# First attention on one core: TensorE's extra work of a pair before the next batch's maxima scores, and VectorE's bias ahead of two pairs' maxima

## The chip, the cores and the metric

The kernel runs on one core of one Trainium2 chip. Its time is in device microseconds (us); a comparison takes the median of several runs. The engines are TensorE (PE, with its weight loads PEld), VectorE (DVE), ScalarE (ACT), GpSimd (POOL) and SyncE (SP), which issues DMAs. Each runs its own queue in program order and waits for the others on semaphores.

## The reference, cut to what matters

Two blocks follow each other, each an attention whose result is multiplied by a gated mixture of experts. The change lies in the first attention alone: 16 batches of 256 tokens, 16 heads of 8 channels, and a bias by relative position ahead of the softmax.

```python
scores = jnp.einsum('bhqd,bhkd->bhqk', Q, K) / math.sqrt(D_K)
scores = scores + _rel_bias_matrix(rel_bias, S)[None]
attn = jax.nn.softmax(scores, axis=-1)
out = jnp.einsum('bhqk,bhkd->bhqd', attn, V)
out = out.transpose(0, 2, 1, 3).reshape(B, S, D_MODEL)
return out @ Wo.T + bo
```

## The kernel before

The heads are taken in pairs, so a batch has eight steps t = 0 to 7. Each pair's scores are computed twice. For batch b + 1, `max_scores` (L736 the bias through a matmul, L742 the scores) fills one of two PSUM tiles, `wide0` for an even t and `wide1` for an odd one, and VectorE's `reduce_maxima` (L1576) takes the row maxima. For batch b, whose maxima are known, `exp_scores` (L767) computes the scores with the keys on partitions and the maxima subtracted. It writes into `wide2`, of which there is one.

`wide2` is emptied in two ways. For an even t ScalarE copies it to SBUF (`take_scores`, L1157), GpSimd adds the bias (L616), and ScalarE takes the exponentials (`exponentials`, L1164). For an odd t VectorE adds the bias while it empties the tile (`add_bias`, L1585), and ScalarE takes the exponentials. The next `exp_scores` waits until the tile is empty.

Between these steps TensorE has other work, all of which writes `wide3`; below it is called the extra work of a step:

- t = 0: `project_out` of batch b - 2 (L810).
- t = 1: `transpose_maxima` of the second half of the maxima (L755), and the first half of `weigh_values` (L782) for the last four heads of batch b - 1.
- t = 2: the second half of that.
- t = 3: `transpose_outputs` of batch b - 1 (L794), and the first half of `weigh_values` for the first four heads of batch b. t = 4: the second half of that.
- t = 5 and 7: `weigh_values` for the next four heads. At t = 5 `transpose_maxima` for batch b + 1 stands ahead of `exp_scores`.
- t = 6: `transpose_back` (L803).

`weigh_values` multiplies the exponentials with the values and waits for the exponentials (semaphore E) of the two pairs that it takes: at t = 5 those of pairs 2 and 3, at t = 7 those of 4 and 5, at t = 1 those of 6 and 7 of the batch before. Half of a weighing is 4 matmuls, which are 8 records in the trace.

ScalarE's queue has an order of its own, written out in `attend_act`. After the copy of an even pair's scores come a copy of outputs (L1147) and the exponentials of the even pair before it; the exponentials of an odd pair stand ahead of the copy:

```python
exponentials(b, 3)
take_scores(b, 4)
copy_group(b, 0, not back)
exponentials(b, 2)
...
exponentials(b, 5)
take_scores(b, 6)
copy_group(b, 1, not back)
exponentials(b, 4)
```

`max_scores` of step t waits until the maxima of step t - 2 are reduced, since these have its tile. VectorE also normalises the outputs of batch b - 1 at t = 3 (`normalise_outputs`, L1594 and L1596), keeps the result of batch b - 2 at t = 0 (`keep_result`, L1602), and in batches 0 to 3 computes the routing of the experts in pieces between the pairs. GpSimd sends 64 scatters of rows from batch 4 on, some after each of its adds. Batch 15 has no next batch, so it has no `max_scores`.

Of the kernel before, what the change touches and what calls it, by code (L numbers as in the profile page):

```python
# [131 lines left out]
def build(nc, x, wpack, vectors, shb, relb, wcat0, wcat1, out):  # L132
# [10 lines left out]
    with ctx:  # L143
# [533 lines left out]
        def _(pe):  # L677
# [47 lines left out]
            def pair_rows(e, n=STK):  # L725
                return slice(e * HALF, e * HALF + n)

            def max_scores(n, u, turn, t):

                if t % 4 == 0:  # L730
                    pe.wait_ge(a[f"stk{u}{t // 4}"], turn * 64 + 64)
                if not isinstance(n, int) or n or t >= 2:
                    pe.wait_ge(a["Ared"], n * NPAIR + (t - 1))
                for e in range(2):
                    b_ = biasA[:, 2 * t + e, :]
                    mm(PA[t % 2][:, e * 2 * S:(e + 1) * 2 * S], turnb[:, :],  # L736
                       bass.AP(tensor=b_.tensor, offset=b_.offset, ap=[list(b_.ap)[0], [P, 2], [1, S]]),
                       start=True, stop=False)
                for c in range(2):
                    qt = 1 - c  # L740
                    for e in range(2):
                        last = mm(PA[t % 2][:, (2 * e + c) * S:(2 * e + c + 1) * S], qst[u][pair_rows(e, TROWS), t, qt * P:(qt + 1) * P],  # L742
                                  kst[u][pair_rows(e, TROWS), t, :], start=False, stop=c == 1)
                last.then_inc(a["A"], 1)

            def transpose_maxima(n, g):
                pe.wait_ge(a["Ared"], n * NPAIR + (4 * g + 4))
                if g == 1 and (not isinstance(n, int) or n >= 2):
                    pe.wait_ge(a["s"], n)
                elif g == 0 and (not isinstance(n, int) or n >= 2):  # L750
                    pe.wait_ge(a["on"], n - 1)
                elif g == 0 and n == 1 or g == 1:
                    pe.wait_ge(a["nmT"], n * 2 + g)
                for q in range(2):
                    last = tr(PXh[0:H0 // 2, q * P:(q + 1) * P], nmax[:, 1 - q, 8 * g:8 * g + 8], identb[:, :])  # L755
                last.then_inc(a["mT"], 1)

            def exp_scores(b, u, t):
                if t % 4 == 0:
                    pe.wait_ge(a[f"M{t // 4}"], b * 32 + 32)  # L760
                if t % 2:
                    pe.wait_ge(a["Sa"], b * (NPAIR // 2) + (t // 2 + 1))
                elif not isinstance(b, int) or b or t:
                    pe.wait_ge(a["Sv"], b * (NPAIR // 2) + t // 2)
                for k in range(2):
                    for e in range(2):
                        last = mm(PB[:, (2 * e + k) * S:(2 * e + k + 1) * S], kst[u][pair_rows(e), t, k * P:(k + 1) * P],  # L767
                                  qst[u][pair_rows(e), t, :], start=True, stop=True)
                last.then_inc(a["B"], 1)

            def weigh_values(b, u, gr, parts=(0, 1)):
                if 0 in parts:
                    pe.wait_ge(a["E"], b * NPAIR + (2 * gr + 2))
                    if gr == 0:
                        pe.wait_ge(a["v_sb"], b + 1)
                    if not isinstance(b, int) or b or gr:
                        pe.wait_ge(a["oTs"], b * 4 + gr)
                for k in parts:
                    for i in range(4):
                        sc = scores[(2 * gr + i // 2) % NSC]  # L780
                        at = (2 * (i % 2) + k) * S
                        last = mm(PO[32 * i:32 * i + DK + 1, 0:S], vaug[u][:, k, 4 * gr + i, :], sc[:, at:at + S],  # L782
                                  start=(k == 0), stop=(k == 1))
                if 1 in parts:
                    last.then_inc(a["PV"], 1)
# [12 lines left out]
            def transpose_back(b):  # L798
                pe.wait_ge(a["on"], b + 1)
                if not isinstance(b, int) or b < NB - 2:  # L800
                    pe.wait_ge(a["nmT"], b * 2 + 5)
                for q in range(2):
                    last = tr(PX[:, q * P:(q + 1) * P], on[:, q, :], ident[:, :])  # L803
                last.then_inc(a["Tn"], 1)

            def project_out(b):
                pe.wait_ge(a["onT"], b + 1)
                pe.wait_ge(rou[0]["kept"], 1)
                for q in range(2):
                    last = mm(PX[:, q * D:(q + 1) * D], onT[:, q * P:(q + 1) * P], wo_sb[:, :], start=True, stop=True)  # L810
                last.then_inc(a["wo"], 1)

            def attend(b, u, turn, back=2, ahead=True):

                for t in range(NPAIR):
                    if t == 5 and ahead:
                        transpose_maxima(b + 1, 0)
                    exp_scores(b, u, t)
                    if ahead:
                        max_scores(b + 1, 1 - u, turn, t)  # L820
                    if t == 0 and back > 1:
                        project_out(b - 2)
                    elif t == 1:
                        transpose_maxima(b, 1)
                        if back:
                            weigh_values(b - 1, 1 - u, 3, (0,))
                    elif t == 2 and back:
                        weigh_values(b - 1, 1 - u, 3, (1,))
                    elif t == 3:
                        if back:  # L830
                            transpose_outputs(b - 1)
                        weigh_values(b, u, 0, (0,))
                    elif t == 4:
                        weigh_values(b, u, 0, (1,))
                    elif t in (5, 7):
                        weigh_values(b, u, t // 2 - 1)
                    elif t == 6 and back:
                        transpose_back(b - 1)
                    if t == 7 and back == 1:
                        pe.wait_ge(a["onT"], 1)  # L840
                        route_pe(0, E0, PX[:, 0:T * E0], PX[:, T * E0:2 * T * E0])
# [122 lines left out]
            for j in range(NDA):  # L964
# [5 lines left out]
                if j in TURN:  # L970
                    b = TURN[j]
# [337 lines left out]
        def _(dve):  # L1309
# [262 lines left out]
            def reduce_maxima(n, t):  # L1572
                dve.wait_ge(a["A"], n * NPAIR + (t + 1))
                if t % 4 == 0 and (not isinstance(n, int) or n):
                    dve.wait_ge(a["mT"], n * 2 + (t // 4 - 1))
                V.tensor_reduce(nmax[:, :, 2 * t:2 * t + 2].rearrange("p c e -> p e c"),  # L1576
                                wide[t % 2][:, :].rearrange("p (e c k) -> p e c k", e=2, c=2),
                                AX.X, ALU.max, negate=True).then_inc(a["Ared"], 1)
# [26 lines left out]
            def attend_dve(b, back=2, ahead=True, part=None):  # L1605
                for t in range(NPAIR):
                    if t % 2:
                        add_bias(b, t)
                    if ahead:
                        reduce_maxima(b + 1, t)  # L1610
                    if part == 0 and t == 1:
                        route_probabilities(0)
                    elif part == 0 and t == 3:
                        route_choose(0, 0)
                    elif part == 0 and t == 6:
                        route_choose(0, 1)
                    elif part == 1 and t == 1:
                        route_weights(0)
                    elif part == 1 and t == 7:
                        route_keep_counts(0, bank[7][:, 0:T * E0], bank[7][:, T * E0:2 * T * E0])  # L1620
                    elif part == 2 and t == 2:
                        route_tiles(0)
                    elif part == 2 and t == 4:
                        route_halves()
                    elif part == 2 and t == 6:
                        route_places()
                    elif part == 3 and t == 2:
                        route_slots(0)
                    elif part == 3 and t == 6:
                        route_rows(0)  # L1630
                    if t == 0 and back > 1:
                        keep_result(b - 2)
                    elif t == 3 and back:
                        normalise_outputs(b - 1)
# [325 lines left out]
```

## Time and profile before

| | us |
|---|---|
| median of 3 runs | 881.09 (879.07 to 881.29) |
| the profiled execution, first to last instruction | 910.7 |
| TensorE busy, with 5530 matmul records | 753.6 |
| VectorE busy | 570.4 |
| ScalarE busy | 494.1 |
| GpSimd busy | 450.4 |

The profiled execution is longer than the runs; the profile gives its span and no other time. Durations below are from this execution. The first attention takes from about 84 to about 415 us of it; batches 4 to 14 run from about 183 to about 387.

### The profile page before, as it was taken

What the parts mean: (1) busy time and instruction counts of PE and PEld (TensorE: products, weight loads), DVE (VectorE), ACT (ScalarE), POOL (GpSimd) and SP (SyncE); (2) the same over time, 40 slices, a digit from 0 to 9 for tenths busy, and PEclk for the clock granted to TensorE, in tenths of its full rate; (3) what the DMA queues carried; (4) which work ended last, traced back from release to release, by engine and by line L of the source; (5) the groups of instructions that cost most, each with busy time, mean ns of one, the idle gap of its engine ahead of it and who ended that gap; (6) DMA issues with size and microseconds to landing.
All of it is one profiled execution on the core that took longest, in us unless ns stands there. A gap on an engine that the chain in (4) does not pass through costs nothing. (4 is left out here: it accounts for less than half of the span.)

```text
span 910.7 us, 17572 instructions
## 1 busy us (share of the span) xinstructions
PE 753.6 (83%) x5530; PEld 516.5 (57%) x5530; DVE 570.4 (63%) x1286; ACT 494.1 (54%) x951; POOL 450.4 (49%) x396
## 2 busy tenths in 40 slices
PE   0977696799999899987999988899987577999960
PEld 0741132233433343336989977798876366999850
DVE  7878889878878887831333357746464474334356
ACT  0753484567778787863445636578631144454531
POOL 7902453468888888841345444400025742444540
PEclk9997798879999999958899999999976678999995
DMA  8995241112222222136667796540001511777738
GB/s 251 323 285 170 95 155 47 48 41 87 84 70 78 89 79 76 51 100 181 207 199 221 219 290 194 185 131 1 2 15 39 154 35 41 198 226 223 219 100 242
DMA packets 112255, 124.08 MB, mean 136 GB/s; under 512 B 10560, under 2 KB 93168, under 8 KB 112208
## 3 DMA queue, kind: packets, MB, share of 16 engines
q1 hardware_dynamic: 104080, 106.71, 39.4%
q0 software_dynamic: 8128, 16.78, 5.2%
q8 instruction: 25, 0.41, 0.2%
q14 instruction: 22, 0.18, 0.1%
HBM read 82.50 MB, written 40.81 MB: 135 GB/s over the span
## 5 line engine op out<-in xcount | busy, mean ns | idle before, releaser
L652 POOL DMA_INDIRECT yg_dram<-work x138 | 133.9, 970 | 178.5 <-DVE work L1685 150.1
L1221 ACT ACTIVATE work<-wide,work 128x256 f32<-128x256 f32 x324 | 130.4, 473 | 117.8 <-PE wide L861 113.8
L1576 DVE TENSOR_REDUCE work<-wide 128x4 bf16<-128x1024 f32 x128 | 156.7, 1227 | 39.4 <-PE wide L742 33.0
L872 PE MATMUL wide<-work 128*128 128x128 f32 x1296 | 162.5, 280 | 0.1
L872 PEld LDWEIGHTS wide<-work 128*128 128x128 f32 x1296 | 156.4, 197 | 0.9 <-issue 0.2
L861 PE MATMUL wide<-xT,work 128*128 128x256 f32 x552 | 133.6, 385 | 12.8 <-issue 9.7
L861 PEld LDWEIGHTS wide<-xT,work 128*128 128x128 f32 x552 | 100.7, 193 | 27.1 <-issue 11.7
L616 POOL TENSOR_TENSOR work<-work,biasT 128x1024 f32<-128x1024 f32 x32 | 75.7, 2367 | 73.9 <-ACT work L1157 73.4
L616 POOL TENSOR_TENSOR yy<-yy,biasT 128x1024 f32<-128x1024 f32 x32 | 75.7, 2364 | 47.3 <-ACT yy L1157 46.2
L736 PE MATMUL wide<-biasA,turnb 128*128 128x512 bf16 x256 | 85.0, 417 | 4.6 <-ACT bufC L1095 3.0
L1164 ACT ACTIVATE yy<-yy 128x1024 f32<-128x1024 f32 x64 | 67.5, 1057 | 37.1 <-DVE yy L1585 37.1
L767 PE MATMUL wide<-work 49*128 49x256 bf16 x512 | 54.1, 292 | 33.8 <-DVE yy L1585 17.9
L1164 ACT ACTIVATE work<-work 128x1024 f32<-128x1024 f32 x64 | 67.4, 1053 | 16.7 <-DVE work L1585 16.4
L1657 DVE COPY xT<-wide 128x256 f32<-128x256 f32 x69 | 29.2, 423 | 69.6 <-PE wide L883 47.8
L608 POOL DMA_INDIRECT xg_dram<-bufB,sloti x64 | 62.8, 981 | 13.5 <-issue 12.6
L608 POOL DMA_INDIRECT xg_dram<-bufC,sloti x52 | 50.2, 965 | 38.5 <-issue 12.9
L1682 DVE TENSOR_TENSOR work<-wide,work 128x256 f32<-128x256 f32 x69 | 29.2, 424 | 55.5 <-PE wide L872 52.2
L767 PEld LDWEIGHTS wide<-work 49*128 49x128 bf16 x512 | 15.0, 96 | 83.2 <-issue 28.0
L742 PE MATMUL wide<-work 48*128 48x256 bf16 x512 | 54.0, 293 | 0.0
L742 PEld LDWEIGHTS wide<-work 48*128 48x128 bf16 x512 | 14.9, 96 | 61.6 <-issue 61.6
L1157 ACT ACTIVATE yy<-wide 128x1024 f32<-128x1024 f32 x32 | 32.5, 1016 | 23.4 <-PE wide L767 20.7
L1585 DVE TENSOR_TENSOR yy<-wide,biasT 128x1024 f32<-128x1024 f32 x32 | 39.0, 1218 | 6.8 <-PE wide L767 6.5
(274 smaller groups left out, 1265.2 us busy)
## 6 DMA issues: line engine op xcount, KB each, us to landing
work<-in_wcat SPq DMA_DIRECT2D x73, 578.0 KB
work<-stk_dram SPq DMA_DIRECT2D x128, 96.0 KB
xg_dram<-empty SPq DMA_DIRECT2D x35, 260.0 KB, 2.6
work<-xg_dram SPq DMA_DIRECT2D x69, 130.0 KB
yy<-yg_dram SPq DMA_DIRECT2D x14, 512.0 KB, 7.0
stk_dram<-yy SPq DMA_DIRECT2D x16, 384.0 KB, 2.9
stk_dram<-yy SPq DMA_DIRECT2D x16, 256.0 KB, 3.1
biasT<-ext_dram SPq DMA_DIRECT2D x1, 3072.0 KB, 15.0
```

Source lines behind the costliest of these rows:

```text
L608: g.indirect_dma_start(out=xg_dram[l], out_offset=bass.IndirectOffsetOnAxis(ap=sloti[k][:, t:t + 1].bitcast(u32), axis=0), in_=xn_sb[l][:, ...
L616: g.tensor_tensor(sc, sc, bass.AP(tensor=bt.tensor, offset=bt.offset + S - 1, ap=[list(bt.ap)[0], [BW, 2], [P, 2], [-1, S]]), ALU.add).the ...
L652: g.indirect_dma_start(out=yg_dram[l], out_offset=bass.IndirectOffsetOnAxis(ap=yid[v][:, s_:s_ + 1].bitcast(u32), axis=0), in_=yb[u][:, s_ ...
L736: mm(PA[t % 2][:, e * 2 * S:(e + 1) * 2 * S], turnb[:, :], bass.AP(tensor=b_.tensor, offset=b_.offset, ap=[list(b_.ap)[0], [P, 2], [1, S]] ...
L742: last = mm(PA[t % 2][:, (2 * e + c) * S:(2 * e + c + 1) * S], qst[u][pair_rows(e, TROWS), t, qt * P:(qt + 1) * P], kst[u][pair_rows(e, TR ...
L767: last = mm(PB[:, (2 * e + k) * S:(2 * e + k + 1) * S], kst[u][pair_rows(e), t, k * P:(k + 1) * P], qst[u][pair_rows(e), t, :], start=True ...
L861: last = mm(HP[u][c // 2][:, (c % 2) * TS:(c % 2 + 1) * TS], wb[v][:, c * P:(c + 1) * P], rows, start=True, stop=True)
L872: last = mm(YP[u][:, s_ * D:(s_ + 1) * D], hb[u][:, c, s_ * P:(s_ + 1) * P], wb[v][:, HID + c * D:HID + (c + 1) * D], start=(c == 0), stop ...
L1164: A(scores[t], scores[t], ACT.Exp).then_inc(a["E"], 1)
L1221: A(hb[u][:, c, :], bank[2 + 2 * u + c // 2][:, (c % 2) * TS:(c % 2 + 1) * TS], ACT.Gelu, bias=wb[v][:, bc:bc + 1]).then_inc(m["gelu"], 1)
L1576: V.tensor_reduce(nmax[:, :, 2 * t:2 * t + 2].rearrange("p c e -> p e c"), wide[t % 2][:, :].rearrange("p (e c k) -> p e c k", e=2, c=2), ...
L1585: V.tensor_tensor(scores[t].rearrange("p (e j q) -> p e j q", e=2, j=2), wide[2][:, :].rearrange("p (e j q) -> p e j q", e=2, j=2), bass.A ...
```

## The change

TensorE: in each step the maxima scores of the next batch are issued after the extra work of the step, where they stood ahead of it. VectorE: the maxima of an even pair are no longer reduced in their own step; in the odd step VectorE first adds the bias, and then reduces the maxima of both pairs. Nothing is added or taken away, and no DMA is moved in SP's or GpSimd's queue.

```diff
@@ attend (TensorE)
                     exp_scores(b, u, t)
-                    if ahead:
-                        max_scores(b + 1, 1 - u, turn, t)
                     if t == 0 and back > 1:
                         project_out(b - 2)
...
                     elif t == 6 and back:
                         transpose_back(b - 1)
+                    if ahead:
+                        max_scores(b + 1, 1 - u, turn, t)
                     if t == 7 and back == 1:
@@ attend_dve (VectorE)
                     if t % 2:
                         add_bias(b, t)
-                    if ahead:
-                        reduce_maxima(b + 1, t)
+                        if ahead:
+                            reduce_maxima(b + 1, t - 1)
+                            reduce_maxima(b + 1, t)
```

On TensorE, the steps t = 4 and t = 5 of a batch before the change; L767 are the scores, L736 and L742 the maxima scores, L782 and L755 the extra work:

```order
L767 MATMUL wide2<-work 128x256 x4
L736 MATMUL wide0<-biasA,turnb 128x512 x2
L742 MATMUL wide0<-work 128x256 x4
L782 MATMUL wide3<-work 9x256 x4
L755 MATMUL wide3<-identb,work 8x128 x2
L767 MATMUL wide2<-work 128x256 x4
L736 MATMUL wide1<-biasA,turnb 128x512 x2
L742 MATMUL wide1<-work 128x256 x4
L782 MATMUL wide3<-work 9x256 x8
```

The same two steps after the change:

```order
L767 MATMUL wide2<-work 128x256 x4
L782 MATMUL wide3<-work 9x256 x4
L736 MATMUL wide0<-biasA,turnb 128x512 x2
L742 MATMUL wide0<-work 128x256 x4
L755 MATMUL wide3<-identb,work 8x128 x2
L767 MATMUL wide2<-work 128x256 x4
L782 MATMUL wide3<-work 9x256 x8
L736 MATMUL wide1<-biasA,turnb 128x512 x2
L742 MATMUL wide1<-work 128x256 x4
```

The weighing of eight matmuls at t = 5 stood behind the maxima scores of its step, and now stands between the scores and them.

On VectorE, the steps t = 3 and t = 4 of batch 2, as a difference (L1585 the bias, L1576 the maxima, L1594 and L1596 the normalising, L1487 the first of a piece of routing):

```order
 L1585 TENSOR_TENSOR work<-wide2,biasT 128x1024
+L1576 TENSOR_REDUCE work<-wide0 128x2x2
 L1576 TENSOR_REDUCE work<-wide1 128x2x2
 L1594 RECIPROCAL work<-wide3 128x32
 L1596 TENSOR_TENSOR work<-wide3,work 128x256
-L1576 TENSOR_REDUCE work<-wide0 128x2x2
 L1487 CAST ecnt0<-ecnti 128x8
```

The maxima of pair 2 (with +) have come behind the bias of pair 3, and those of pair 4 (with -) have left their place ahead of the routing.

## Rows read from the trace of the kernel before

**Rows 1.** The page's first line.

```profile
span 910.7 us, 17572 instructions
```

**Rows 2.** Windows: stretch, length, busy us and records by engine, granted clock, DMA share, GB/s.

```profile
213.90:232.10 18.20, 17.29 (x174) 6.77 (x170) 15.19 (x16) 14.18 (x20) 15.33 (x10) 1.00 0.26 80
304.75:323.90 19.15, 17.05 (x174) 6.79 (x170) 15.23 (x15) 14.39 (x20) 16.23 (x11) 1.00 0.25 76
...
sum 164.40, PE 154.88 PEld 60.98 DVE 136.94 ACT 128.09 POOL 137.96; mean PE 17.21 PEld 6.78 DVE 15.22 ACT 14.23 POOL 15.33
```

**Rows 3.** Line L782, 200 to 378 us: idle before it by releaser, us and times.

```profile
  ACT work L1164: 5.4, 12
...
  ACT yy L1164: 2.4, 10
```

**Rows 4.** Timeline, steps 4 to 7 of one batch: start, us, engine, what, idle before.

```profile
213.93 0.39 PE L767 MATMUL wide<-work 49*128 49x256 bf16 x4
...
215.03 1.02 ACT L1157 ACTIVATE yy<-wide 128x1024 f32<-128x1024 f32 x1 [1.91 <-PE wide L767]
...
215.72 1.23 DVE L1576 TENSOR_REDUCE work<-wide 128x4 bf16<-128x1024 f32 x1 [1.42 <-PE wide L742]
...
216.22 1.06 ACT L1164 ACTIVATE work<-work 128x1024 f32<-128x1024 f32 x1
...
217.33 1.05 PE L782 MATMUL wide<-work 128*9 128x256 f32 x16
...
218.31 0.39 PE L767 MATMUL wide<-work 49*128 49x256 bf16 x4
...
218.64 0.60 PE L736 MATMUL wide<-biasA,turnb 128*128 128x512 bf16 x2
...
219.50 0.44 PE L803 MATMUL wide<-ident,work 128*128 128x128 f32 x2
...
220.24 1.06 ACT L1164 ACTIVATE yy<-yy 128x1024 f32<-128x1024 f32 x1
...
221.35 1.05 PE L782 MATMUL wide<-yy,work 128*9 128x256 f32 x16
```

**Rows 5.** Timeline, steps 0 to 3 of the next batch.

```profile
222.34 0.39 PE L767 MATMUL wide<-work 49*128 49x256 bf16 x4
...
223.52 0.71 PE L810 MATMUL wide<-packed,work 128*128 128x128 f32 x4
...
224.13 1.06 ACT L1164 ACTIVATE yy<-yy 128x1024 f32<-128x1024 f32 x1
224.16 0.39 PE L767 MATMUL wide<-work 49*128 49x256 bf16 x4
...
225.65 0.62 PE L782 MATMUL wide<-yy,work 128*9 128x256 f32 x8
...
226.48 0.39 PE L767 MATMUL wide<-work 49*128 49x256 bf16 x4 [0.21 <-DVE work L1585]
...
228.48 0.39 PE L767 MATMUL wide<-work 49*128 49x256 bf16 x4 [0.19 <-ACT work L1157]
...
231.68 0.36 DVE L1594 RECIPROCAL work<-wide 128x32 f32<-128x32 f32 x1 [0.31 <-PE wide L794]
232.07 0.42 DVE L1596 TENSOR_TENSOR work<-wide,work 128x256 f32<-128x256 f32 x1
232.12 0.39 PE L767 MATMUL wide<-work 49*128 49x256 bf16 x4
```

**Rows 6.** Timeline, batch 15 at t = 5.

```profile
400.44 1.90 PE L782 MATMUL wide<-work 128*9 128x256 f32 x16 [0.69 <-ACT work L1164]
```

**Rows 7.** Line L1576, 84 to 200 us: idle before it, us and times.

```profile
  PE wide L742: 12.1, 17
```

**Rows 8.** Timeline, TensorE in batch 4: scores of t = 0 and t = 2.

```profile
183.31 0.61 PE L767 MATMUL wide<-work 49*128 49x256 bf16 x4 [4.98 <-DVE yy L1585]
...
189.72 0.61 PE L767 MATMUL wide<-work 49*128 49x256 bf16 x4
```

## The prediction

> **What bounds the stage now.** I read the windows of the batches first. One row is one batch; the reader is to see that no engine is full for all of it. Nine batches take 164.4 us, 18.27 each, with TensorE busy for 17.2, GpSimd 15.3, VectorE 15.2 and ScalarE 14.2 [rows 2]. TensorE is nearly full, but busy time of pipelined matmuls doesn't say what it waits for. So I then asked for the waits of single lines, and last for the timeline of one batch.
>
> The line to look at is L782, the weighing. From 200 to 378 us, some ten batches, its weight loads stood until a ScalarE exponential ended 22 times [rows 3], about twice in each batch. The timeline says where: at t = 5 and t = 7. I call E0 to E7 the starts of the scores (L767) of the eight steps.
>
> At t = 4 the scores start at 213.93. ScalarE copies them from 215.03, then copies a group of outputs, then takes the exponentials of pair 2 from 216.22 to 217.28. The weighing of t = 5 starts at 217.33, 0.05 after that end, and E6 follows 0.98 later, at 218.31 [rows 4]. Likewise from E6: the exponentials of pair 4 run from 220.24 to 221.30, the weighing of t = 7 starts at 221.35, and the next E0 comes at 222.34 [rows 4, 5]. So these two pairs of steps are set by a chain: scores of the even step, copy, exponentials, weighing, scores of the next even step. It is 3.40 + 0.98 = 4.38 us from E4 to E6, and 3.04 + 0.99 = 4.03 from E6 to E0. TensorE uses the time ahead of the weighing for the maxima scores of the odd step: these fill a gap that is there anyway.
>
> The other two pairs are different. E0 to E2 is 4.14 us and ends with a wait of 0.21 for VectorE's bias; E2 to E4 is 5.64, with 0.19 of waiting for the copy, and is otherwise TensorE's own work [rows 5]. The four make 18.19.
>
> **The change, pair by pair.** First the cost of what moves. The maxima scores take from 218.64 to 219.50, 0.86 us [rows 4].
>
> *E4 to E6.* The weighing of t = 5 still can't start before the exponentials of pair 2 end, since ScalarE's order has not changed: 3.40 after E4. The maxima scores of t = 5 now come behind it, and the scores E6 behind these. 3.40 + 0.98 + 0.86 = 5.24, so +0.86. Ahead of the weighing TensorE stands idle for what the maxima scores filled. Batch 15, which has no maxima scores, shows this gap: there the same weighing waited 0.69 for the same exponentials [rows 6]. The lower bound: ScalarE began pair 2's exponentials 2.29 after E4, but pair 4's only 1.93 after E6 [rows 4]. TensorE was late with results behind the long transposes of t = 3, and if the new order takes that lateness away the chain is 0.36 shorter: +0.50. I take +0.86, because the transposes still stand ahead of E4.
>
> *E6 to E0.* 3.04 + 0.99 + 0.86 = 4.89: +0.86. I see no lower bound here other than a ScalarE that is a tenth earlier, since its copy of pair 6 waits for E6 alone once the bias is early.
>
> *E0 to E2.* The weighing of t = 1 waits for the exponentials of pair 6, which end at 224.13 + 1.06 = 225.19, 2.85 after E0 [rows 5]. Before, it came to 225.65 by TensorE's own queue, so that wait was covered. Now the queue gets there sooner: start at 2.91, 0.62 of weighing (0.83 to the next scores less the 0.21 of waiting), 0.86 of maxima scores, so E2 at 4.39: +0.25. VectorE's bias, the limit before, no longer queues behind the maxima of pair 0 and ends well ahead. The other end: nothing waits, and only the 0.21 goes: -0.21. I take +0.25, by the same chain as in the other pairs.
>
> *E2 to E4.* The weighing of t = 2 waits for nothing. The wait for the copy (0.19) goes, as the bias of pair 1 and with it ScalarE's queue are earlier: -0.19. The other end is 0. At t = 3 the long transposes and the weighing (E3 to E4, 228.48 to 232.12) need the same time in either order.
>
> Sum: 0.86 + 0.86 + 0.25 - 0.19 = +1.78 a batch; some of the recorded 0.62 of the short weighing overlaps what follows (a long one, twice the matmuls, is followed after 0.98), so I take +1.7. From batch 4 to 14 these are 11 batches without routing: **+18.7 us**. Bounds: 0.50 + 0.86 - 0.21 - 0.19 = +0.96, or 10.6 us; and 0.86 + 0.86 + 0.25 + 0 with 0.3 on top for late maxima (below) = +2.27, or 25 us.
>
> *VectorE's move, in these batches.* It costs nothing where a later maximum is still in time for its reader. One place is close. At t = 5 the transposes of the maxima for batch b + 1 wait for the maxima of pair 3 and for the outputs to be normalised, both behind the maxima scores of t = 3, which have moved behind the transposes. Counted from E4: these maxima scores' last part starts 0.32 ahead of it; a reduction starts 0.93 after that (214.79 by the 0.86 from 213.93, to 215.72) and takes 1.23 [rows 4], so it ends near 1.84; normalising takes from 231.68 to 232.49, 0.81 [rows 5], so 2.65. Transposes 0.2 and the scores 0.33 bring TensorE to the weighing at about 3.2, ahead of the 3.40 at which its exponentials are ready. The exponentials cover it by 0.2 us; a VectorE later by half a microsecond would cost 0.3 a batch.
>
> *Batches 0 to 3.* Here VectorE has the routing to do, up to 5 us at a time, and its order counts. Before its reductions it waited 12.1 us in 17 places for maxima scores [rows 7], many of them right ahead of a piece of routing. With the reduction of the even pair behind the bias, the routing starts without that wait. TensorE has idle time there already, so its new waits cost less, but batch 1 with little routing has the chain of the later ones. I take a quarter of the 12.1 us as won, **-3 us**; bounds 0 and half, -6. Batch 15 is unchanged.
>
> Net: 18.7 - 3 = **+15.7 us**. It is a difference within the profiled execution, 910.7 us long [rows 1], which is 3.4% above the median of the runs; I put it on the median unscaled (scaling would take off 0.5): 881.1 + 15.7 = **896.8**, say 897. All later stages start from the end of this one, so nothing behind it hides the difference.
>
> **The rivals.** *The weighing's exponentials are ready in time* (faster). The earlier bias frees the score tile and ScalarE's queue, so that TensorE's own work alone sets the pace. For it: VectorE's bias ended the wait at E2, and VectorE waited long for maxima scores. It decides if the exponentials end before TensorE gets to the weighing, some 2 us after the even scores; rows 4 have them end at 3.35 and 2.99, and the copy ahead of them can't start before the scores are there. It would win the 0.4 of waits in rows 5 in 11 batches, 4.4 us, and 6 in the first four: 871.
>
> *TensorE's clock falls* (slower still). The new gaps at t = 5, t = 7 and t = 1 could bring the granted clock down to its lower level, 1.2 GHz. In batch 4, after 4.98 us of idleness, E0 to E2 took 183.31 to 189.72, 6.41 us, where it takes 4.14 at the full clock [rows 5, 8]: +2.3. One such pair in each of 11 batches is 25 us more: 922. Against it: a batch with 2.1 us of TensorE not busy kept a granted clock of 1.00 [rows 2]; the changed one would have about 2.7. The Trainium skill (TensorE: Matmul & The Clock Gate, section "A second HAM failure mode: psum-queue depth-cycling") tells of a kernel whose clock swung back and forth because TensorE was briefly idle between groups of matmuls. By that rule this rival would be the likelier one; the batches of this trace, which have such gaps and keep the clock, speak against it.
>
> *GpSimd sets the pace, and the order changes nothing.* GpSimd has 15.3 us of adds and scatters in each batch of 18.2. If its queue is the bound, a batch takes what it takes: 881. Against it, it is idle for 2.9 us a batch [rows 2].
>
> *VectorE is late at t = 5* (slower): the maxima and the normalising come after the exponentials. 0.3 a batch on top, 900 and somewhat over, up to 905 with the other upper bounds.
>
> **Chances.** The chain as costed 0.70; VectorE late as well 0.10; the clock falls 0.08; exponentials in time, faster, 0.07; GpSimd's pace 0.05, most of it no change. The time is that of the likeliest, 897. The range leaves out the clock, the faster case and no change, 0.20 in all, and takes in the bounds: 885.5 (10.6 - 6 on the median) to 907 (25 and a little). Within 0.3%, 2.6 us, which is about what a measurement of this kernel can tell, counts as the same: same 0.04; faster 0.08; slower 0.88.
>
> **What would show it.** Right: batches 4 to 14 take 19.7 to 20 us each; E4 to E6 and E6 to E0 grow by about 0.86, the weighings at t = 5 and t = 7 stand idle 0.6 to 1 us for L1164 each, and L736 follows L782 directly ahead of E6 and E0; VectorE waits less for L742 between 84 and 200 us. Wrong: the exponentials of pairs 2 and 4 end less than 2.5 us after E4 and E6; or L755 at t = 5 starts over 3 us after E4; or the granted clock in the windows of these batches is below 1.00; or batches stay near 18.2.

## The result, and the profile after

| | us | ratio to before, 95% interval |
|---|---|---|
| before, 13 runs | 881.09 (876.21 to 887.79) | |
| changed, 13 runs | 890.11 (884.93 to 894.21) | 1.0109 (1.0083 to 1.0134) |
| changed, a second comparison | 887.52 (883.77 to 892.26) | 1.0073 (1.0040 to 1.0107) |

The change makes the kernel slower by 0.7 to 1.1%, 6.4 to 9.6 us. The direction is as forecast, the amount about half of the 15.7.

The profiled execution of the kernel before, from which all rows ahead of the prediction come, was 30 us over the median; so the kernel before was profiled once more, and where the two differ the second is used. The pair times below are differences of starts of L767 in the timelines, as most of the batches from 5 on have them.

| us | before, first profile | before, second | changed |
|---|---|---|---|
| span | 910.7 | 880.1 | 883.0 |
| E0 to E2 | 4.15 | 4.14 | 4.12 and 4.21 by turns |
| E2 to E4 | 5.64 | 5.64 | 5.17 |
| E4 to E6 | 4.38 | 4.24 | 4.58 |
| E6 to E0 | 4.03 | 3.73 | 4.70 |
| one batch | 18.20 | 17.75 | 18.57 and 18.65 |
| batches 4 to 14 | 203.3 | 198.3 | 205.8 |
| batches 0 to 3 | 101.4 | 104.2 | 104.1 |

A second profile of the changed kernel gives the same pair times, 205.6 for batches 4 to 14 and 104.9 for batches 0 to 3.

The whole spans of single executions don't compare as well as the stages do. What stands behind batch 14 took 496.9 us in the second profile of the kernel before and 492.4 in the changed kernel's, so that the spans differ by 2.9 us although batches 4 to 14 differ by 7.5; in the first profile it took 524.1, which is most of its 30 us.

One batch of the changed kernel as a window, in the columns of [rows 2]:

```profile
204.74:223.31 18.57, 16.53 (x174) 7.07 (x170) 15.18 (x15) 14.33 (x20) 15.35 (x11) 1.00 0.26 79
```

VectorE, ScalarE and GpSimd do the same work as in [rows 2]. TensorE has 2.0 us of the batch in which it isn't busy, and its granted clock stays at 1.00 from batch 5 to batch 14.

The idle time ahead of the weighing, L782, from 200 to 378 us (answers to [rows 3]):

```profile
  ACT yy L1164: 30.1, 36
...
  ACT work L1164: 1.9, 9
```

The weighings that wait for pairs 4 and 6 (`yy`) now stand for 30.1 us, against 2.4 before. The weighing of t = 5 (`work`) waits less than before, 1.9 against 5.4. This is the first sign that one term of the sum went another way.

The timeline of one batch of the changed kernel, from E4 to the second E2 (answers to [rows 4, 5]):

```profile
214.03 0.38 PE L767 MATMUL wide<-work 49*128 49x256 bf16 x4
...
214.34 0.62 PE L782 MATMUL wide<-work 128*9 128x256 f32 x8
214.53 1.02 ACT L1157 ACTIVATE yy<-wide 128x1024 f32<-128x1024 f32 x1 [1.21 <-PE wide L767]
...
215.45 0.38 ACT L1147 ACTIVATE work<-wide 128x256 f32<-128x256 f32 x1
...
215.72 1.06 ACT L1164 ACTIVATE work<-work 128x1024 f32<-128x1024 f32 x1
215.76 0.42 DVE L1596 TENSOR_TENSOR work<-wide,work 128x256 f32<-128x256 f32 x1
...
216.33 0.27 PE L755 MATMUL wide<-identb,work 128*8 128x128 bf16 x2 [0.50 <-DVE work L1596]
...
216.53 0.39 PE L767 MATMUL wide<-work 49*128 49x256 bf16 x4
...
216.86 1.05 PE L782 MATMUL wide<-work 128*9 128x256 f32 x16
217.06 1.23 DVE L1585 TENSOR_TENSOR yy<-wide,biasT 128x1024 f32<-128x1024 f32 x1 [0.87 <-PE wide L767]
...
217.84 0.60 PE L736 MATMUL wide<-biasA,turnb 128*128 128x512 bf16 x2
...
218.32 1.06 ACT L1164 ACTIVATE yy<-yy 128x1024 f32<-128x1024 f32 x1 [1.22 <-DVE yy L1585]
...
218.61 0.38 PE L767 MATMUL wide<-work 49*128 49x256 bf16 x4
...
219.28 1.01 ACT L1157 ACTIVATE yy<-wide 128x1024 f32<-128x1024 f32 x1
...
221.56 1.05 PE L782 MATMUL wide<-yy,work 128*9 128x256 f32 x16 [0.82 <-ACT yy L1164]
...
222.54 0.61 PE L736 MATMUL wide<-biasA,turnb 128*128 128x512 bf16 x2
...
223.31 0.38 PE L767 MATMUL wide<-work 49*128 49x256 bf16 x4
...
226.20 0.62 PE L782 MATMUL wide<-yy,work 128*9 128x256 f32 x8 [0.68 <-ACT yy L1164]
...
227.52 0.38 PE L767 MATMUL wide<-work 49*128 49x256 bf16 x4
```

The waits that the forecast expected are there at t = 7 (0.82) and t = 1 (0.68), and the maxima scores L736 follow the weighing directly ahead of E6 and E0. At t = 5 the picture is another: the transposes L755 wait 0.50 for VectorE's normalising, and the weighing then starts at 216.86, only 0.08 after the exponentials of pair 2 end (215.72 + 1.06).

The same place in the second profile of the kernel before:

```profile
233.20 0.39 PE L767 MATMUL wide<-work 49*128 49x256 bf16 x4
...
233.71 1.02 ACT L1157 ACTIVATE yy<-wide 128x1024 f32<-128x1024 f32 x1 [1.32 <-PE wide L767]
...
234.39 0.62 PE L782 MATMUL wide<-work 128*9 128x256 f32 x8
...
235.07 0.38 ACT L1147 ACTIVATE work<-wide 128x256 f32<-128x256 f32 x1 [0.34 <-PE wide L782]
...
235.35 1.05 ACT L1164 ACTIVATE work<-work 128x1024 f32<-128x1024 f32 x1
...
236.46 1.05 PE L782 MATMUL wide<-work 128*9 128x256 f32 x16 [0.17 <-ACT work L1164]
...
237.44 0.39 PE L767 MATMUL wide<-work 49*128 49x256 bf16 x4
237.87 1.02 ACT L1157 ACTIVATE yy<-wide 128x1024 f32<-128x1024 f32 x1
...
240.18 1.05 PE L782 MATMUL wide<-yy,work 128*9 128x256 f32 x16
...
241.17 0.39 PE L767 MATMUL wide<-work 49*128 49x256 bf16 x4
```

Here ScalarE's copy of outputs, L1147, stands between the copy of the scores and the exponentials of pair 2, and waits 0.34 for the weighing of t = 4. In the changed kernel that weighing comes right behind the scores, so L1147 starts 1.42 after E4 instead of 1.87, and the exponentials end 2.75 after E4 instead of 3.20.

### The profile page after: what moved, and what is told of

Its sections match the earlier page's. It is cut to its first block and busy times, and to the rows that moved or that the text cites. A ratio compares the mean times of both kernels' runs of the same rounds, so it can differ in the third digit from the quotient of the medians.

```text
span 883.0 us, 17574 instructions
## 1 busy us (share of the span) xinstructions
PE 723.7 (82%) x5530; PEld 505.9 (57%) x5530; DVE 576.2 (65%) x1286; ACT 496.5 (56%) x951; POOL 451.6 (51%) x396
## 5 line engine op out<-in xcount | busy, mean ns | idle before, releaser
L1576 DVE TENSOR_REDUCE work<-wide 128x4 bf16<-128x1024 f32 x128 | 153.1, 1224 | 14.4 <-PE wide L742 14.4
L872 PE MATMUL wide<-work 128*128 128x128 f32 x1296 | 159.6, 277 | 0.0
L872 PEld LDWEIGHTS wide<-work 128*128 128x128 f32 x1296 | 154.0, 194 | 0.6
L736 PE MATMUL wide<-biasA,turnb 128*128 128x512 bf16 x256 | 82.9, 408 | 8.7 <-DVE work L1576 3.8
L767 PE MATMUL wide<-work 49*128 49x256 bf16 x512 | 52.7, 286 | 20.7 <-DVE yy L1585 13.6
L782 PE MATMUL wide<-yy,work 128*9 128x256 f32 x512 | 40.2, 412 | 19.0 <-ACT yy L1164 18.8
L742 PE MATMUL wide<-work 48*128 48x256 bf16 x512 | 52.7, 286 | 0.0
L1585 DVE TENSOR_TENSOR yy<-wide,biasT 128x1024 f32<-128x1024 f32 x32 | 39.2, 1225 | 20.0 <-PE wide L767 19.8
L1585 DVE TENSOR_TENSOR work<-wide,biasT 128x1024 f32<-128x1024 f32 x32 | 39.2, 1224 | 17.1 <-PE wide L767 16.6
L742 PEld LDWEIGHTS wide<-work 48*128 48x128 bf16 x512 | 14.8, 95 | 59.6 <-issue 59.6
```

The lines of the kernel that those rows point to most:

```text
L736: mm(PA[t % 2][:, e * 2 * S:(e + 1) * 2 * S], turnb[:, :], bass.AP(tensor=b_.tensor, offset=b_.offset, ap=[list(b_.ap)[0], [P, 2], [1, S]] ...
L872: last = mm(YP[u][:, s_ * D:(s_ + 1) * D], hb[u][:, c, s_ * P:(s_ + 1) * P], wb[v][:, HID + c * D:HID + (c + 1) * D], start=(c == 0), stop ...
L1585: V.tensor_tensor(scores[t].rearrange("p (e j q) -> p e j q", e=2, j=2), wide[2][:, :].rearrange("p (e j q) -> p e j q", e=2, j=2), bass.A ...
```

## The experiments

Edits are against the changed kernel unless another is named. Times are medians, with the ratio to the kernel before on the same chip and its 95% interval.

**Both kernels again.** No edit.

> The kernel before against itself, for a second profile of it and for what the comparison shows where nothing is changed: ratio 1.000 within 0.003. Batches 5 to 14 again 18.2 us each with E6 to E0 at 4.0. If theory B holds, batches 0 to 3 take about 101 us again with 34 us of routing operations; if these two scatter by several us from one execution to the next, theory B is weak. Batch 15 shows whether the lower clock there comes back.

> The changed kernel once more, for a second profile of it. Theory A (the gaps ahead of the weighings cost the time): batches 5 to 14 again take 18.6 us each, E6 to E0 4.7, and the ratio to the kernel before is 1.008 to 1.013. Theory B (a good part of the loss lies in batches 0 to 3, where VectorE's routing operations are held up by GpSimd's adds): the routing operations between 84 and 200 us take about 41 us again, against 34 before, and batches 0 to 3 about 104 us against 101. Theory C (the loss lies behind the first attention or is chance): ratio nearer to 1.003, the share of the first attention that was seen in the profile, 3 us.

Measured: before 881.11, ratio 0.9996 (0.9960 to 1.0032); changed 887.52, 1.0073. What follows is in the section above: the batch of 18.2 us, on which the forecast was built, is most of the first profile's, and 17.75 most of the second's. The first profile has both: its batches 9 and 14 take 17.75 and 17.74.

**One half of the change at a time.** TensorE's new order with VectorE's old one:

```diff
                         add_bias(b, t)
-                        if ahead:
-                            reduce_maxima(b + 1, t - 1)
-                            reduce_maxima(b + 1, t)
+                    if ahead:
+                        reduce_maxima(b + 1, t)
```

> TensorE in the changed order, VectorE in the order of before. Theory A: the gaps are TensorE's, so E6 to E0 stays at 4.7 and batches 5 to 14 take 18.6 or more (up to 19, as VectorE's bias now waits behind maxima scores that come later). Theory B: the routing pieces keep the old neighbours but not the old times; routing operations anywhere from 34 to 41 us. Rival (VectorE's order is what costs): batches back at 18.2. Time by A: 890 or a little over; by the rival 881.

Measured: 913.62, ratio 1.0370 (1.0312 to 1.0428); batches of 19.8 and 21.2 us by turns. VectorE and TensorE in one of them, behind the scores E1 at 241.09:

```profile
241.40 1.23 DVE L1576 TENSOR_REDUCE work<-wide 128x4 bf16<-128x1024 f32 x1 [0.49 <-PE wide L742]
...
242.87 1.22 DVE L1585 TENSOR_TENSOR work<-wide,biasT 128x1024 f32<-128x1024 f32 x1
243.10 0.27 PE L755 MATMUL wide<-identb,work 128*8 128x128 bf16 x2 [1.63 <-DVE bufA L1602]
```

The bias of pair 1 begins 1.78 after E1, since the reduction of pair 0 and `keep_result` stand ahead of it and the maxima scores of t = 0 come late; TensorE's transposes wait 1.63 for the same queue. TensorE's half alone costs more than the two together.

The two lengths of a batch are a matter of TensorE's clock. Here is one of each as a window:

```profile
239.47:259.24 19.77, 16.42 (x176) 7.15 (x171) 15.27 (x15) 14.41 (x21) 15.32 (x11) 1.00 0.24 74
259.24:280.42 21.18, 17.83 (x174) 7.38 (x170) 15.26 (x15) 14.45 (x21) 15.31 (x11) 0.92 0.22 69
```

In the longer one the granted clock fell to its lower level, 1.2 GHz, behind the wait of 1.63 at t = 1; in the other the same wait left it at 1.00. Five such batches of the profiled execution, 1.4 us longer each, make about 7 of the 31 us.

VectorE's new order with TensorE's old one (against the kernel before, the edit is the VectorE part of the diff alone):

```diff
                     exp_scores(b, u, t)
+                    if ahead:
+                        max_scores(b + 1, 1 - u, turn, t)
...
-                    if ahead:
-                        max_scores(b + 1, 1 - u, turn, t)
```

> VectorE in the changed order, TensorE in the order of before. Theory A: the gap ahead of the weighings is filled again, E6 to E0 back at about 4.0 and E4 to E6 at 4.4; E0 to E2 may gain what VectorE's earlier bias gives (0.2): batches of 18.0 to 18.2. Theory B: batches 0 to 3 keep most of their loss, some 103 to 104 us, and the time is 883 to 885. Rival (VectorE's order costs by itself): batches of 18.6.

Measured: 889.02, ratio 1.0082 (1.0049 to 1.0115); batches of 18.4 us. TensorE's idle time ahead of the maxima scores L736, from 205 to 380 us:

```profile
  DVE work L1576: 28.3, 47
```

The maxima scores of an even step need the tile of the even pair two steps before, which is reduced late now, and as they stand ahead of the extra work all of TensorE's queue waits with them. So VectorE's half needs late maxima scores in the even steps. Each half alone is slower than before; the effects don't add.

**The odd steps apart.** The forecast charged the change for three places: maxima scores behind the weighings at t = 1, 5 and 7. This kernel puts them back ahead there, and keeps all the rest:

```diff
                     exp_scores(b, u, t)
+                    if ahead and t in (1, 5, 7):
+                        max_scores(b + 1, 1 - u, turn, t)
...
-                    if ahead:
+                    if ahead and t not in (1, 5, 7):
                         max_scores(b + 1, 1 - u, turn, t)
```

> VectorE in the changed order; TensorE in the changed order too, except at t = 1, 5 and 7, where the maxima scores stand ahead of the weighing again. Theory A (the maxima scores are lost time only behind a weighing that waits for exponentials): E6 to E0 falls from 4.7 to about 3.8 to 4.0, E2 to E4 stays at 5.2, E4 to E6 at 4.3 to 4.6; batches of 17.4 to 17.9, and a time of 878 to 884 with the loss in batches 0 to 3 still there. Rival (VectorE's order holds the batches at 18.4 to 18.6, whatever TensorE does): batches as in the run with VectorE's order alone, 18.4.

Measured: 877.19, ratio 0.9932 (0.9903 to 0.9962): faster than the kernel before. Pair times 3.44, 5.57, 4.68, 3.84; most batches 17.53 (two of 18.6, with a mean granted clock of 0.91). Against the changed kernel E6 to E0 falls by 0.86 and E0 to E2 by 0.7, E2 to E4 grows by 0.4, and E4 to E6 grows by 0.1. So in the changed kernel the late maxima scores cost what was charged at t = 7, and nothing at t = 5, where the weighing stands behind the wait of L755 in either order.

The same with VectorE's old order, and the opposite one (old order of VectorE, maxima scores behind the extra work at t = 1, 5 and 7 alone):

> As the run before, with VectorE in the order of before. If moving TensorE's order costs so much with the old VectorE order because the bias of an odd pair then stands behind maxima scores that come late, E0 to E2 and E2 to E4 stay long (5 to 6, and 5.2 to 5.7), since at t = 0, 2, 4, 6 the maxima scores still stand behind the extra work: batches of 18.5 to 20, time 885 to 905. If it was the weighings at t = 1, 5 and 7 that cost it, batches come back to 18 and the time to 881.

> The kernel before, with the maxima scores behind the weighing at t = 1, 5 and 7 alone. By theory A each of E4 to E6 and E6 to E0 grows by 0.4 to 0.9 over the kernel before (to 4.6 to 5.1, and 4.5 to 4.9), E0 to E2 by up to 0.3, and nothing else changes: batches of 18.8 to 19.8, time 888 to 897. If only VectorE's order mattered, batches stay at 17.8 to 18.2 and the time at 881.

Measured: 896.05, ratio 1.0141 (1.0103 to 1.0178), and 900.05, ratio 1.0187 (1.0146 to 1.0229).

The second of these kernels shows the chain of the forecast by itself. At t = 4 its maxima scores still stand ahead of the weighing; only those of t = 1, 5 and 7 have moved. From E4 to E6 (ScalarE's lines are shifted by 2):

```profile
218.91 0.39 PE L767 MATMUL wide<-work 49*128 49x256 bf16 x4
...
220.78 0.38 ACT L1149 ACTIVATE work<-wide 128x256 f32<-128x256 f32 x1 [0.34 <-PE wide L782]
...
222.16 1.05 PE L782 MATMUL wide<-work 128*9 128x256 f32 x16 [1.03 <-ACT work L1166]
...
223.91 0.38 PE L767 MATMUL wide<-work 49*128 49x256 bf16 x4
```

ScalarE's copy of outputs waits 0.34 for the weighing of t = 4, as in the kernel before. The weighing of t = 5 starts 3.25 after E4, having stood 1.03 for its exponentials, and E4 to E6 is 5.00: 0.76 more than before, where the changed kernel has 4.58. E6 to E0 is 4.47 (0.74 more), E0 to E2 4.54 and 4.63 by turns (0.4 to 0.5 more), E2 to E4 5.37 (0.27 less). A batch takes 19.38 to 19.48, 1.6 to 1.7 more than before. So the forecast's +1.7 is about what the odd steps cost by themselves, with VectorE's old order; what the even steps and VectorE's order together give back was not in its sum.

The four kernels and the two halves together:

| late maxima scores | VectorE old | VectorE new |
|---|---|---|
| at no step | 1 (before) | 1.0082 |
| at t = 1, 5, 7 | 1.0187 | not run |
| at t = 0, 2, 3, 4, 6 | 1.0141 | 0.9932 |
| at all | 1.0370 | 1.0073, 1.0109 |

With VectorE's old order the two sets of steps cost 1.9% and 1.4%, and both together about the sum; the 1.4% includes three batches in which the granted clock fell (20.2 us instead of 18.9), and the kernel with all of them late had five. With the new order the even steps (and t = 3) turn from a loss into a gain, from 1.0082 to 0.9932. The odd ones stay a loss: 1.4 to 1.8%, some 12 to 16 us.

**The transposes at t = 3.** The list in the edit above becomes (1, 3, 5, 7), so that these maxima scores also stand ahead of the long transposes.

> The changed kernel, with the maxima scores ahead of the extra work at t = 1, 3, 5 and 7 (at t = 3 they now stand ahead of the long transposes too), and behind it at t = 0, 2, 4 and 6. Theory: with them behind the transposes, VectorE's normalising ends too late for the transposes of the maxima at t = 5, which waited 0.50 us for it, and that wait is the lateness left in E4 to E6. Ahead of the transposes the second reduction of t = 3 comes early, the normalising waits only for the transposes, the 0.50 goes, E4 to E6 falls from 4.68 to about 4.2 and a batch to about 17.1 us: 873 to 875. Rival: the lateness behind the long transposes comes back, as in the kernel before: the scores' copy of t = 4 starts about 1.1 us after E4 instead of 0.50, E4 to E6 stays at 4.3 to 4.7, E2 to E4 at 5.6, and the time at 877 or above.

Measured: 872.55 (868.67 to 877.01), ratio 0.9899 (0.9864 to 0.9933). One of its batches as a window:

```profile
206.04:223.08 17.04, 16.83 (x175) 6.69 (x172) 14.99 (x16) 14.16 (x21) 15.35 (x11) 1.00 0.28 86
```

And TensorE from E4 to E6 (the lines of `exponentials` are shifted by 2 in this kernel):

```profile
215.13 0.39 PE L767 MATMUL wide<-work 49*128 49x256 bf16 x4
...
215.64 1.02 ACT L1159 ACTIVATE yy<-wide 128x1024 f32<-128x1024 f32 x1 [1.32 <-PE wide L767]
...
216.82 1.06 ACT L1166 ACTIVATE work<-work 128x1024 f32<-128x1024 f32 x1
216.86 0.28 PE L755 MATMUL wide<-identb,work 128*8 128x128 bf16 x2
...
218.25 1.05 PE L782 MATMUL wide<-work 128*9 128x256 f32 x16
...
219.24 0.39 PE L767 MATMUL wide<-work 49*128 49x256 bf16 x4
```

The transposes no longer wait for the normalising, and the weighing starts 0.37 after its exponentials end (217.88): E4 to E6 is 4.11, and nothing in it waits for ScalarE. The rival of this run, a later copy of the scores behind the transposes, is not seen: L1159 starts 0.51 after E4. TensorE is now busy for 16.8 of 17.04 us.

**VectorE's order in batches 0 to 3.** In this kernel both engines have the order of the kernel before in batches 0 to 3, and the changed one from batch 4 on: `attend` takes `old=True` there and issues the maxima scores ahead of the extra work, and `attend_dve` goes by `part`.

```diff
-                        if ahead:
+                        if ahead and part is None:
                             reduce_maxima(b + 1, t - 1)
                             reduce_maxima(b + 1, t)
+                    if ahead and part is not None:
+                        reduce_maxima(b + 1, t)
```

> Both orders of before in batches 0 to 3, both changed orders from batch 4 on. Theory B (some 3 us or more of the loss lies in batches 0 to 3, where VectorE's routing operations run into GpSimd's adds): routing operations at 33 us and batches 0 to 3 at about 101 to 104 us; the time comes down by 2 to 4 us from the changed kernel's, to 884 to 886. If the loss is all in the later batches: 888, as the changed kernel.

Measured: 886.85, ratio 1.0049 (1.0020 to 1.0077); batches 0 to 3 take 104.2 us, as in the second profile of before, and as in the changed kernel (104.1 and 104.9). In the traces the order of these batches is worth nothing. The ratio does lie 2 to 5 us below the changed kernel's two, which were taken in other comparisons; no trace shows where such a gain would be. But VectorE's waits had gone, as forecast. Idle time ahead of L1576 from 84 to 200 us in the changed kernel, against 12.1 us in 17 places [rows 7]:

```profile
  PE wide L742: 1.2, 2
```

What came in their place is in VectorE's rows. Two engines in batch 0, second profile of the changed kernel:

```profile
93.26 2.36 POOL L616 TENSOR_TENSOR yy<-yy,biasT 128x1024 f32<-128x1024 f32 x1 [3.62 <-ACT yy L1157]
93.36 2.41 DVE L1437 COPY rt<-lg 128x256 f32<-128x256 f32 x1
95.58 2.23 POOL L577 TENSOR_TENSOR bufC<-bufC,shb_bc 128x1024 f32<-128x1024 f32 x1
95.69 2.39 DVE L1438 TENSOR_TENSOR rt<-lg,tmpa 128x256 f32<-128x256 f32 x1
```

And the same two operations of VectorE in the first profile of the kernel before:

```profile
91.40 0.28 DVE L1437 COPY rt<-lg 128x256 f32<-128x256 f32 x1
91.59 0.42 DVE L1438 TENSOR_TENSOR rt<-lg,tmpa 128x256 f32<-128x256 f32 x1
```

A copy of 0.28 us takes 2.41 when it starts just behind a GpSimd add, and ends 0.15 after it. Between 84 and 200 us the 60 routing operations take 40.8 us in the changed kernel, 33.7 and 32.9 in the kernel before, and 33.5 in the kernel of this experiment. The sum goes with VectorE's order alone: it is 41 with VectorE's half of the change and 32 with TensorE's. With the new order 11 of the operations take more than 1.5 us, with the old one 6 to 8, and each of them ends 0.03 to 0.55 us behind a GpSimd add.

**Short adds on GpSimd.** Both kernels, with GpSimd's bias of the even pairs in batches 0 to 3 cut to 16 of 256 columns:

```diff
-                sc = scores[t % NSC].rearrange("p (e j q) -> p e j q", e=2, j=2)
+                w = 16 if b < 4 else S
+                sc = scores[t % NSC].rearrange("p (e j q) -> p e j q", e=2, j=2)[:, :, :, 0:w]
...
-                                                ap=[list(bt.ap)[0], [BW, 2], [P, 2], [-1, S]]),
+                                                ap=[list(bt.ap)[0], [BW, 2], [P, 2], [-1, w]]),
```

> The changed kernel; in batches 0 to 3 GpSimd adds the bias of the even pairs over 16 of each 256 columns only, so the rest of that bias is left out there. Batches 4 to 15 are as they were. Theory: VectorE's routing operations in batches 0 to 3 are held while a GpSimd add of 2.36 us runs; the changed order puts more of them beside such adds (60 operations take 40.8 us between 84 and 200 us, against 33 in the kernel before). With short adds they take 25 us or less, the same as in the kernel before with short adds, and batches 0 to 3 take 5 to 10 us less than the 104 they took: 878 to 883. Rival: the operations take as long as before whatever GpSimd does, and only the exponentials of the even pairs come earlier: the sum stays near 40 us and the batches near 104.

> The kernel before with the same edit: in batches 0 to 3 GpSimd adds the bias of the even pairs over 16 of each 256 columns only, the rest of that bias is left out there. Theory of the holding: its routing operations, 33 us with the long adds, come to the same sum as in the changed kernel with short adds, 25 us or less. Then the two orders can be compared without the holding: if the changed order really saves VectorE's waits ahead of the routing, as the prediction had it, batches 0 to 3 of the changed kernel are now about 3 us shorter than these; if not, they are equal or longer.

Measured: 871.24 (ratio 0.9855, 0.9799 to 0.9911) and 867.63 (0.9828, 0.9779 to 0.9878). The routing operations take 23.4 us in the one and 23.6 in the other, and batches 0 to 3 take 88.3 and 90.1. The changed kernel's rows beside a short add:

```profile
92.88 0.28 DVE L1438 COPY rt<-lg 128x256 f32<-128x256 f32 x1
...
93.12 0.55 POOL L617 TENSOR_TENSOR yy<-yy,biasT 128x64 f32<-128x64 f32 x1 [4.72 <-ACT yy L1158]
...
93.64 2.36 POOL L577 TENSOR_TENSOR bufC<-bufC,shb_bc 128x1024 f32<-128x1024 f32 x1
...
94.44 1.84 DVE L1442 TENSOR_TENSOR hot<-eidx,tmpb 128x256 f32<-128x256 f32 x1
```

The copy is back at 0.28, and an operation that starts beside the long add that is left (L577) is held again, 1.84. So the long adds hold VectorE, and more of its routing meets them in the changed order: with short ones two operations take more than 1.5 us, in either order. Without them the new order is 1.7 us shorter in batches 0 to 3, one execution each; with them that is lost. The run doesn't separate the holding from the earlier exponentials that short adds also give, but the equal sums of 23.4 and 23.6 do show that the 7 us between the orders came from the adds.

## Why the prediction was right in direction and too large

Its terms against the second profile of before, in us a batch:

| | forecast | measured |
|---|---|---|
| E4 to E6 | +0.86 | +0.34 |
| E6 to E0 | +0.86 | +0.97 |
| E0 to E2 | +0.25 | -0.02 and +0.07 |
| E2 to E4 | -0.19 | -0.47 |
| sum | +1.78 | +0.82 and +0.90 |

Batches 4 to 14 grew by 7.3 and 7.5 us in the two profiles of the changed kernel, where 18.7 were forecast, and batches 0 to 3 by nothing to 0.7, where 3 were to be won. The 6.4 to 9.6 us of the runs agree with that. One batch of the second profile of before, batch 5, took 1.5 us more than those behind it, with a granted clock of 0.92 from E2 to E4 and 0.77 from E4 to E6; without that the growth is 9 us.

That the time lies within the forecast range is in part luck. For batches 4 to 14 the forecast had 10.6 to 25 us, and 7.3 to 9 is below that; the range held because it left room for a gain in batches 0 to 3, which didn't come. Of the signs named for being right, E6 to E0 grew about as said, but batches took 18.6 us and not 19.7 to 20, and the weighing of t = 5 doesn't stand idle for 0.6. None of the signs of being wrong came either: the exponentials end 2.75 after E4 and 2.90 after E6, L755 starts 2.30 after E4.

*E4 to E6 is the step that failed.* It said that the weighing "still can't start before the exponentials of pair 2 end, since ScalarE's order has not changed: 3.40 after E4". ScalarE's order hadn't changed, but what its queue waited for had: the copy L1147, which stands ahead of these exponentials, waits for the weighing of t = 4, and the change moved that weighing forward past the maxima scores. The exponentials end 2.75 after E4, and the weighing starts at 2.83 instead of 3.26. These 0.43 are most of the 0.52 between +0.86 and +0.34; the other 0.09 is the size of the moved block, below. The kernel that moves the maxima scores at t = 1, 5 and 7 alone leaves the weighing of t = 4 where it was, and there the step comes out as forecast (3.25 after E4, E4 to E6 longer by 0.76). The text asked what is queued behind TensorE's waits, and not who waits for the work that comes earlier. The lower bound (+0.50) named a shorter chain, but another cause, TensorE's lateness behind the transposes; the second profile has the copy 0.51 after E4 in the old order too, and the weighing still comes only at 3.26, held by L1147. The first profile shows that too, in batch 9: copy 0.51 after E4, L1147 with a wait of 0.34 for L782, weighing at 3.25. The forecast was read from a batch in which the later copy hid it.

*VectorE late at t = 5*, a rival with 0.10, came true in part. L755 waited 0.50 for the normalising, which ended 2.15 after E4. The exponentials covered it at the weighing, as the text said, where both come within 0.1. The cost came one step later: E5 is late, so its bias and the exponentials of pair 5 are, and the copy of E6 stands behind these (0.67 after E6 instead of 0.43). That is the 0.2 by which the weighing of t = 7 starts later (2.95 after E6 instead of 2.74). The kernel with early maxima scores at t = 3 takes the wait away, and some of the lateness: its copy of E6 comes 0.58 after E6.

*E6 to E0 and E0 to E2* went by the mechanism: the weighing waits for its exponentials, the maxima scores come behind it. The size of a moved block was 0.77, not 0.86: 222.54 to 223.31, since scores that follow maxima scores directly start 0.23 after L742 (223.08 to 223.31), where the next operation in [rows 4] came 0.32 after it and later. At t = 1 the forecast 2.91 + 0.62 + 0.86 became 2.89 + 0.55 + 0.77.

*E2 to E4* gained 0.47: the wait for the copy, 0.19, and the closer order of the blocks (0.77 and 0.55) in its two steps.

*Batches 0 to 3.* The waits for maxima scores did go, 12.1 us to 1.2. The step "many of them right ahead of a piece of routing" took the freed time as won; instead the routing moved to where GpSimd adds, and took 7 us longer.

*The other rivals.* TensorE's clock stayed at 1.00 in the changed kernel's batches 5 to 14, with waits of 0.82 and 0.68. The rival was not far off: with TensorE's half alone the clock fell in every second batch, at a price of 1.4 us and not 2.3. GpSimd's pace isn't the bound, since other orders run batches of 17.04 us with the same 15.35 of GpSimd. *Exponentials in time*, priced at 871, was wrong for this change but not for the mechanism: the order with maxima scores ahead at t = 1, 3, 5, 7 reaches 872.55 with it. That the two numbers are close is luck: 871 was 4.4 us won in batches 4 to 14 and 6 in the first four, while this kernel takes 189.5 us for batches 4 to 14 (8.8 less than before) and 104.8 for the first four (no less).

## What to carry to other kernels

When work is moved behind a wait on one engine, something else moves ahead of it: list who waits for that as well, through the queues of the other engines, since it may shorten the very chain that the sum is built on. Where two engines exchange buffers, move an operation past a wait only in the steps in which its consumer also moved: here late maxima scores paid in the even steps, whose reductions came late, and cost 12 to 16 us in the odd ones. A profiled execution that is 30 us over the median deserves a second profile before its pair times are added up.

## What the runs showed of the hardware

VectorE's operations with two inputs in SBUF, and its copy from SBUF to SBUF, were held until a GpSimd add (of 2.36 and 2.23 us in the rows above) had ended: 0.28 and 0.42 us became 2.41 and 2.39. Its reductions and bias adds, which read PSUM, took 1.21 to 1.23 us throughout, beside such adds too. The Trainium skill says this (SBUF — State Buffer, section "Who interferes with whom"): the two engines share one pair of ports, which whoever is first keeps for a whole instruction, and of VectorE's operations those that use it include copies and casts in a faster mode, and those with two SBUF inputs where GpSimd's operation reads SBUF as well. The rows above agree, in what is held and for how long.

TensorE's granted clock fell to its lower level in single batches of some of these orders: behind a wait of 1.63 us with TensorE's half alone, in every second batch; and with early maxima scores at t = 1, 5 and 7 in two batches, at the weighing of t = 3, where TensorE's longest wait of the batch had been 0.19. The waits alone don't tell the batches with a fall from those without.

The same instruction order ran at two paces with a granted clock of 1.00 in each: most batches of the first profile of before took 18.2 us, its batches 9 and 14 took 17.75 and 17.74, and so did most of the second profile and of the kernel before with short adds, from batch 5 on. The difference first shows in ScalarE's copy of E4, 1.07 after the scores start instead of 0.51, while TensorE's own records there are the same. What causes it stays open.
